# The rise of a running maximum: a Relu with bias on ScalarE in place of a maximum on VectorE

### Which function is being tuned?

```python
def wkv(time_decay, time_first, k, v):
    w = -jnp.exp(time_decay)
    ...
    def step(carry, kv):
        aa, bb, pp = carry
        kk, vv = kv
        ww = u + kk
        qq = jnp.maximum(pp, ww)
        ...
        ww2 = pp + w
        qq2 = jnp.maximum(ww2, kk)
        e1b = jnp.exp(ww2 - qq2)
        e2b = jnp.exp(kk - qq2)
        return ((e1b * aa + e2b * vv, e1b * bb + e2b, qq2), out)
```

### What does the change do?

The array mt held max(y, w), with w = -exp(time_decay) in negdec; VectorE made it, and ScalarE's exp_past took exp(w - mt), with w as bias. Now ScalarE makes mt = Relu(y + exp(time_decay)) = max(y, w) - w, and exp_past takes exp(-mt) without a bias. The new instruction stands in ScalarE's list ahead of exp_key. VectorE's key_minus_past, which writes yk, now also waits until ScalarE has read the yk of the item before.

```diff
+            def rise_of_max(n):
+                l = n // NG
+                act.wait_ge(S["y_done"], n + 1)
+                if n >= 1:
+                    act.wait_ge(S["e3_done"], n)
+                act.activation(mt, yk, ACT.Relu, bias=expdec[:, l:l + 1]).then_inc(S["m_done"], 1)
+
             def exp_past(n):
                 act.wait_ge(S["m_done"], n + 1)
...
-                act.activation(cur(e3b), seqs(mt), ACT.Exp, bias=negdec[:, n // NG:n // NG + 1],
-                               scale=-1.0).then_inc(S["e3_done"], 1)
+                act.activation(cur(e3b), seqs(mt), ACT.Exp, scale=-1.0).then_inc(S["e3_done"], 1)
...
+                do(rise_of_max, s - 1)
                 do(exp_key, s - 1)
                 do(exp_past, s - 1)
...
             def key_minus_past(n):
                 dve.wait_ge(S["p_scanned"], n + 1)
+                if n >= 1:
+                    dve.wait_ge(S["m_done"], n)
                 dve.tensor_tensor(seqs(yk), seqs(bank[4][:, :]), prev(pm), ALU.subtract).then_inc(S["y_done"], 1)
-
-            def step_of_max(n):
-                l = n // NG
-                dve.wait_ge(S["y_done"], n + 1)
-                if n >= 1:
-                    dve.wait_ge(S["e3_done"], n)
-                dve.tensor_scalar(mt, yk, negdec[:, l:l + 1], None, ALU.max).then_inc(S["m_done"], 1)
...
                 do(key_below_max, s - 1)
-                do(step_of_max, s - 1)
                 do(own_over_past, s - 1)
```

### What does the profiler show before the change?

The page is one execution under the profiler, slowest core; times in us unless marked ns, Lnnn a source line. Parts: engine busy times, 40 slices in busy tenths (PEclk is TensorE's granted clock), DMA queues, the critical chain, the costliest instruction groups (busy, mean ns, idle before and its releaser), DMA issues.

```text
span 1007.3 us, 11452 instructions
## 1 busy us (share of the span) xinstructions
PE 951.0 (94%) x3202; PEld 495.0 (49%) x3202; DVE 647.9 (64%) x1285; ACT 460.6 (46%) x761; POOL 105.8 (11%) x89
## 2 busy tenths in 40 slices
PE   7999999999999999999999987899999999789998
PEld 2566656665666566664444452333333333234443
DVE  3565666565666665644444447899999999536664
ACT  3434243433343153321111235888888888663221
POOL 0000000000000000000000002242424242220000
PEclk9999999999999999998999978999999999979999
DMA  9200000000000003003555300000000000014333
GB/s 357 83 1 1 1 1 4 1 1 1 3 0 0 0 1 87 1 1 84 148 138 133 83 1 0 0 1 0 1 0 1 1 1 1 1 44 90 80 85 84
DMA packets 17504, 38.25 MB, mean 38 GB/s; under 512 B 2416, under 2 KB 2672, under 8 KB 16944
## 3 DMA queue, kind: packets, MB, share of 16 engines
q1 hardware_dynamic: 17456, 37.68, 13.7%
HBM read 36.23 MB, written 1.44 MB: 37 GB/s over the span
## 4 chain that ended last, share of the span: by engine, by line
PE 74%; DVE 11%; issue 7%; ACT 6%; POOL 1%; DMA 0%; DVEq 0%; SPq 0%; ACTq 0%; POOLq 0%
PE bank L383 10%; PE bank L391 6%; PE bank L503 6%; PE bank L510 5%; PE bank L375 5%; PE bank L711 3%; PE bank L700 3%; PE bank L704 3%; PE bank L423 3%; PE bank L406 3%; PE bank L405 3%; PE bank L393 3%; PE bank L364 3%; PE bank L403 3%; PE bank L619 2%
## 5 line engine op out<-in xcount | busy, mean ns | idle before, releaser
L810 ACT ACTIVATE feat<-bank 128x512 f32<-128x512 f32 x128 | 75.7, 596 | 178.6 <-PE bank L383 178.4
L383 PE MATMUL bank<-stack,wfeat 128*128 128x512 f32 x256 | 127.5, 603 | 0.7 <-DVE stack L1273 0.7
L1279 DVE TENSOR_TENSOR scores<-bank,consts 128x384 f32<-128x384 f32 x128 | 71.0, 555 | 55.8 <-PE bank L393 53.3
L391 PE MATMUL bank<-feat 128*128 128x256 f32 x256 | 83.7, 409 | 4.7 <-DVE scores L1279 4.7
L1371 DVE SCALAR_TENSOR_TENSOR hh<-bank,gb 128x512 f32<-128x512 f32 x64 | 44.2, 692 | 60.0 <-PE bank L503 60.0
L801 ACT ACTIVATE stack<-bank 64x512 f32<-64x512 f32 x64 | 37.8, 590 | 88.0 <-PE bank L375 88.0
L619 PE MATMUL bank<-wk,wrwkv 128*128 128x512 f32 x128 | 63.0, 615 | 11.7 <-DVE wk L1534 10.1
L391 PEld LDWEIGHTS bank<-feat 128*128 128x128 f32 x256 | 40.4, 189 | 57.4 <-issue 36.8
L503 PE MATMUL bank<-nrm,wmoe 128*128 (+1 forms) x128 | 66.4, 606 | 0.0
L510 PE MATMUL bank<-hh,wmoe 128*128 128x512 f32 x128 | 64.1, 592 | 0.0
L1285 DVE TENSOR_SCALAR den<-bank 128x4 f32<-128x4 f32 x64 | 10.4, 162 | 81.8 <-PE bank L406 81.8
(11 more groups left out here) (181 smaller groups left out, 1810.7 us busy)
## 6 DMA issues: line engine op xcount, KB each, us to landing
gb<-gates SPq DMA_DIRECT2D x96, 256.0 KB, 4.1
wrwkv<-in_wrwkv_dram SPq DMA_DIRECT2D x1, 3328.0 KB, 19.3
wgu<-in_wgu_dram SPq DMA_DIRECT2D x1, 1152.0 KB, 21.2
x<-in_x_dram SPq DMA_DIRECT2D x4, 256.0 KB, 4.2
wmoe<-in_keys_dram SPq DMA_DIRECT2D x1, 1024.0 KB, 10.0
wmoe<-in_vals_dram SPq DMA_DIRECT2D x1, 1024.0 KB, 11.9
out_dram<-x SPq DMA_DIRECT2D x4, 256.0 KB, 6.5
wdn<-in_wdn_dram SPq DMA_DIRECT2D x1, 576.0 KB, 22.0
```

The lines of the kernel that those rows point to most:

```text
L383: pe.matmul(bank[FEAT[f % 2]][:, :], wfeat[:, h, :], stack[:, s, h, :], start=True, stop=True).then_inc(S["feat_done"], 1)
L391: pe.matmul(bank[SC][:, 0:T], fk[:, b * T:b * T + P], fq[:, b * T:(b + 1) * T], start=True, stop=True)
L810: act.activation(feat[:, p % 2, (f // 2) % 2, f % 2, :], bank[FEAT[f % 2]][:, :], ACT.Exp).then_inc(S["feat_exp"], 1)
L1279: dve.tensor_tensor(scores[:, i, :], bank[SC][:, 0:3 * P], causal, ALU.mult).then_inc(S["masked"], 1)
```

### How long did it take before?

| | |
|---|---|
| time, median of 3 (lowest to highest) | 1008.26 us (1007.92 to 1012.46) |
| profiled execution: its time; its span | 1009.1 us; 1007.3 us |
| busy in the span: TensorE, VectorE, ScalarE, GpSimd | 951.0, 647.9, 460.6, 105.8 us |
| busy in the 200 us from 640 to 840 us, where the RWKV steps repeat: TensorE, VectorE, ScalarE | 189.9, 187.0, 171.1 us |
| granted TensorE clock in those 200 us | 1.00 |

### What was predicted before the run?

The prediction took a ring through VectorE, TensorE and ScalarE, repeating every 16.72 us, as the bound. VectorE's saving gave nothing and fifteen items paid 0.38 us: 1008.3 + 5.7 = 1014.0 us, range 1010.5 to 1016.5 us.

### Did it help?

Slower: a run takes 0.84% more time than it did.

| | before | after |
|---|---|---|
| time, median (lowest to highest), 9 executions each | 1008.65 us (1007.51 to 1013.47) | 1017.17 us (1016.30 to 1022.87) |
| ratio | | 1.0084, 95% interval 1.0061 to 1.0106 |
| span of the profiled execution | 1007.3 us | 1014.5 us |
| busy in the span: TensorE, VectorE, ScalarE | 951.0, 647.9, 460.6 us | 955.8, 642.7, 467.6 us |

By the medians the changed kernel is slower by 8.5 us. VectorE did lose 5.2 us of work and ScalarE gained 7.0 us; the sum of both says nothing of the time.

A forecast was written before the change was run, and what follows sets the result against it.

The forecast's parts named there:

- the step that held: Repeating steps: the Relu ahead of exp_key holds ScalarE 0.61 us, so weigh_value starts 0.38 us later in each.
- VectorE's relief was worth nothing: Ahead of the second normalization: dropping the maximum's 0.40 us only lengthens the idle time, 0.42 to about 0.8 us; no gain.
- the 6.4 us that such a bound would have given back: Rival, sixteen items: VectorE, busy 94%, bounds the stage; 0.40 us saved each, 1001.9 us; chance of over 0.5% faster 0.08.
- Fifteen items at 0.38 us, 5.7 us in all: The stage's items after the first: each pays 0.38 us for the Relu, 5.7 us in all.
- The first item cost next to nothing: First of sixteen items: ScalarE waits for VectorE's key_below_max there, so the Relu fits ahead at no cost.
- the step that broke the range: Outside the sixteen items: no change counted and no term for TensorE's clock; range ended at 1016.5 us.

The follow-up runs named there:

- second comparison: The changed kernel once more, unedited, six more executions beside eleven of the kernel before: 1019.29 us against 1010.35 us, ratio 1.0085.

### Why the prediction missed its range, though not its direction

**The main cause, and the step that held.** The kernel is slower because the new Relu stands in ScalarE's in-order list ahead of exp_key, the exponential that VectorE needs next, at a place where ScalarE has no idle time. It holds ScalarE for 0.61 us; 0.22 us of that fall into time in which VectorE still had other work, and 0.39 are lost. A full step went from 16.72 to 17.11 us, where the prediction had put 0.38 us on each. These steps hold 6.4 of the 8.5 us. With the same Relu moved a few places forward, into 0.70 us in which ScalarE waits for TensorE, the step is 16.71 us again and the time 1.0011 of before (0.9995 to 1.0026), with 1.0 us left in the first two steps. That run isolates the place: the engine, the operation, its 0.71 us, the number of instructions and the new wait of key_minus_past are all the same. The Trainium skill, in "ScalarE: Activation LUTs", section "What ACT_TABLE_LOAD costs", says that a per-partition bias adds about 93 ns to an activation and that neighbouring ones overlap by about as much. The traces agree: exp_past took 0.71 us with its bias and 0.62 without, and the Relu of 0.71 us is followed by the next start after 0.61.

**That VectorE's relief was worth nothing: right.** The maximum took 0.48 us ahead of a normalization that waits for ScalarE's rstd2. The prediction held that its removal would only lengthen that wait. Without it the wait grew from 0.42 to 0.82 us. With the Relu added and the maximum kept, thirteen steps took 224.27 us, within 0.01 us of the changed kernel, where it is gone; with the maximum dropped and nothing added, a step stayed at 16.71 us and the time at 0.9983 of before (0.9962 to 1.0005). VectorE was busy in 94% of this stage and its work still did not bound it: the 6.4 us that such a bound would have given back did not appear in any run. "ScalarE: Activation LUTs" of the Trainium skill, under "Rules for kernel authors", says to use VectorE for relu and max. Here VectorE's maximum took 0.48 us and ScalarE's Relu 0.71, which agrees, but the difference did not set the time; the place in the list did.

**Fifteen items at 0.38 us, 5.7 us in all: too small by 0.7 us.** The stage grew by 6.37 us. Fourteen intervals gave 0.397 us each, 0.02 more than forecast, though the steps are not all of the 16.72 us that the forecast had read: one in four took 17.33 us before and one 16.24, and each grew alike. The first interval gave 0.81. The sum took it at the price of a full step, but there the pipeline is not full: VectorE had already been waiting 1.49 us for exp_key, had no other work to hide a part of the Relu, and so paid all of its 0.61 us (the wait became 2.10). The other 0.2 us are a lead that was lost at the low clock: the changed kernel came into this interval 0.32 us earlier, but the clock rose at about 614 us in both traces, so a product that took 1.30 us before took 1.49, and of the 0.32 us 0.13 were left at the next product (615.25 against 615.38). The first item cost next to nothing, as forecast: its Relu stands where ScalarE had waited 0.68 us for VectorE.

**No term for TensorE's clock: the step that broke the range.** The forecast left the rest of the kernel as it was, and its range ended at 1016.5 us; the measured median was 1017.17, and a second comparison gave the same ratio (1.0084 and 1.0085). The stage's 6.4 us alone, on the 1008.65 us of before, would have given 1015.0, inside the range. In the first trace after, 1.39 us beyond the stage come from one place: TensorE sits idle 3.4 us ahead of the last item's ffn_up in both kernels, and then its next two products took 1.98 us before (granted clock 1.00) and 3.37 us after (0.57 over four microseconds, mostly the 1.2 GHz level). A second trace lost 2.7 us there. With three spare products in that idle time the two took 1.99 us again, at a clock of 1.00. Over all executions with a recorded clock, 30 of the kernel before and 15 of the changed one, the means of the times differ by 7.85 us and the mean granted clocks are 0.9776 and 0.9761. A straight line through both, with one slope for the clock, puts the difference at equal clock at 6.6 us, close to the stage's 6.4, and leaves 1.2 us to the lower clock. That is an estimate: with the 17 executions of the second comparison alone it gives 7.1 us, and by the medians the difference is 8.5 us and not 7.85. The Trainium skill, in "TensorE: Matmul & The Clock Gate", section "What's actually happening", says that the matmuls one kernel runs at the low clock at its start vary in number from one execution to the next. The traces agree in part, at another place: the changed kernel's two lost 1.39 and 2.7 us, and in all six with the same 3.4 us of idle time the clock fell in four and held in two.

**What stays open.** Whether the change makes that fall likelier, or fifteen executions drew it more often, is not settled. The longer step is not needed for it, since the kernel with the maximum dropped, whose steps are those of before, had it too; but all three traces with the longer step had it, and only one of three with the steps of before. The intervals of both ratios, 1.006 to 1.011, hold the 6.4 us of the stage alone (1.0063) only near their lower end.

### What carries over to other kernels?

Before moving work from a busy engine to a less busy one, find the wait behind the work on the first and the work behind it on the second: a shortening ahead of a wait gives nothing, and a lengthening is paid less only what its reader still has to do. If the work must move, put it into a gap of the receiving engine; here three places further up in ScalarE's list made the difference between 0.39 us a step and nothing in a full step. Price the first steps of a pipeline by their own rows, and give a range some room for the clock at idle times of TensorE behind the place of the change.

### What did the runs show of the hardware?

The granted clock after an idle time of TensorE is not a property of the idle time's length alone: after 3.39 to 3.40 us it was at 1.00 in two traces and at 0.54 to 0.63 over four microseconds in the others, and two products took 1.98 or 3.2 to 3.8 us. With the Relu added and the maximum kept, a fall came behind an idle time of 1.65 us, which the changed kernel passed at 1.00. From 640 to 860 us, in the repeating steps, on the other hand, the clock held at 1.00 in every trace, and thirteen steps of two different kernels agreed within 0.01 us.
